# Routing work moved from a stage of its own into the events of the attention pipeline before it

### Which function is being tuned?

```python
h = h + _L0_attn_ref(_layernorm(h), wq, wk, wv, wo)     # 32 heads of 16, causal, 8 key heads
h = h + _L0_ffn_ref(_layernorm(h), gamma, beta, bases, slopes, output_scale)

# inside _L0_ffn_ref: x is the normed h, so a second layernorm follows the first
xf = ((x - mu) * rsqrt(var + eps) * gamma + beta).reshape(N, D)
slope_sign = sign(mean(spline_slopes, axis=-1))          # 64 tiles x 8 features
tile_sigs, cluster_sigs = ...                            # signs by feature; 8 tiles a cluster
best_cluster = argmax(sign(xf) @ cluster_sigs.T)
tile_idx = argmax(where(in_cluster, sign(xf) @ tile_sigs.T, -inf))
x_slice = xf[:, 8 features of tile_idx]
tile_min, tile_max = least and greatest of x_slice over all tokens of a tile
...                                                      # lookup of a spline by the place in between
return x + out
```

### Which lines change?

The route phase is gone. Its work is a list of events of the attend phase, once a sequence, between the units of the next sequence; for the last sequence they run behind the last unit. Four things are made in another way: elementwise work goes by quarters (128 tokens by 512), the signs are transposed and multiplied on TensorE with a weight matrix that holds 8 for a tile's features and 2048 for its cluster's, times the slope signs; h stays in SBUF and goes to memory once; and the sequence loop is written out in full, so that waits compare with constants. In the project phase the spreading of the slope signs over partitions falls away. The product's first event comes one step earlier.

```diff
+    weigh = f(8) * (feature // SLICE == n) + f(2048) * (feature // (SLICE * NCLUSTER) == n // NCLUSTER)
...
-        PRODUCT, PRODUCT_TAKEN = [LAG + 13 + 4 * t for t in range(NT)], [LAG + 16 + 4 * t for t in range(NT)]
-        H_STORE, H_LOAD = PRODUCT_TAKEN[-1] + 2, PRODUCT_TAKEN[-1] + 12
+        PRODUCT, PRODUCT_TAKEN = [LAG + 12 + 4 * t for t in range(NT)], [LAG + 15 + 4 * t for t in range(NT)]
+        STATS, AGGR = [n + 2 for n in PRODUCT_TAKEN], PRODUCT_TAKEN[-1] + 4
+        CENTRE = AGGR + 4
+        AGAIN, AGAIN_AGGR = [CENTRE + 4 + 2 * t for t in range(NT)], CENTRE + 13
+        SCALED = [AGAIN_AGGR + 4 + t for t in range(NT)]
+        AFFINE = [n + 2 for n in SCALED]
+        SIGN = [AFFINE[0] + 4 + 2 * t for t in range(NT)]
+        H_STORE, H_LOAD = AGAIN_AGGR, SCALED[-1] + 6
+        SIGN_TURN, SIGN_TAKEN = [SIGN[-1] + 4 + 3 * t for t in range(NT)], [SIGN[-1] + 6 + 3 * t for t in range(NT)]
+        KEY = SIGN_TAKEN[-1] + 2
+        KEYED, KEY_MAX, CHOSEN = KEY + 2, KEY + 4, KEY + 6
+        PICK, PICKED = [KEY + 8 + t for t in range(NT)], [KEY + 13 + t for t in range(NT)]
+        ENDS, SPREAD_ENDS, FOLD, BEST = KEY + 18, KEY + 20, KEY + 23, KEY + 25
...
             @block.gpsimd
...
+                def add_centred(q, t):
+                    if t == 0:
+                        pool.wait_ge(rstd_ready, q * 2 + 1)
+                    pool.tensor_scalar(centred[:, t], h[:, t], mv[0][:, t, 0:1], r[0][:, t:t + 1], ALU.subtract, ALU.mult).then_inc(centred_ready, 1)
+                    pool.wait_ge(centred_ready, q * NT + t + 1)
+                    pool.tensor_tensor(h[:, t], h[:, t], centred[:, t], ALU.add).then_inc(hn_ready, 1)
+
+                def affine(q, t):
+                    pool.wait_ge(xf_ready, q * NT + t + 1)
+                    pool.tensor_tensor(xf[:, t], xf[:, t], gamma[:], ALU.mult).then_inc(gamma_done, 1)
+                    pool.wait_ge(gamma_done, q * NT + t + 1)
+                    pool.tensor_tensor(xf[:, t], xf[:, t], beta[:], ALU.add).then_inc(affine_done, 1)
...
             @block.scalar
...
+                def take_sign(q, t):
+                    act.wait_ge(affine_done, q * NT + t + 1)
+                    act.activation(sign[:, t], xf[:, t], ACT.Sign).then_inc(sign_ready, 1)
...
+                    act.copy(sign_t[:, c], ps[PRODUCT_BANK][:]).then_inc(sign_taken, 1)
...
             @block.vector
...
+                def pick(q, t):
+                    dve.wait_ge(chosen, q + 1)
+                    dve.wait_ge(affine_done, q * NT + t + 1)
+                    dve.tensor_tensor(picked[:, t].rearrange("p (n s) -> p n s", s=SLICE), xf[:, t].rearrange("p (n s) -> p n s", s=SLICE),
+                                      keep["onehot"][:, q * NT + t].unsqueeze(2).to_broadcast([P, NTILE, SLICE]), ALU.mult).then_inc(pick_ready, 1)
...
+                           [(CHUNK_LO, lower)] + [(PRODUCT_TAKEN[t], at_tile(take_product, t)) for t in range(NT)]
+                           + [(STATS[t], at_tile(first_stats, t)) for t in range(NT)]
+                           + [(AGGR, at_last(aggregate(0))), (AGGR + 1, at_last(variance(0)))]
+                           + [(AGAIN[t], at_tile(second_stats, t)) for t in range(NT)]
+                           + [(AGAIN_AGGR, at_last(aggregate(1))), (AGAIN_AGGR + 1, at_last(variance(1)))]
+                           + [(SCALED[t], at_tile(scale, t)) for t in range(NT)]
+                           + [(KEYED, at_last(take_key)), (KEY_MAX, at_last(greatest)), (CHOSEN, at_last(choose))]
+                           + [(PICK[t], at_tile(pick, t)) for t in range(NT)]
+                           + [(PICKED[t], at_tile(gather, t)) for t in range(NT)]
+                           + [(ENDS, at_last(find_ends)), (SPREAD_ENDS, at_last(spread_ends)), (FOLD, at_last(fold)), (BEST, at_last(best))])
...
             @block.tensor
...
+                def turn_sign(q, c):
...
+                    for t in range(NT):
+                        last = pe.transpose(ps[PRODUCT_BANK][:, t * P:(t + 1) * P], sign[:, t, c * P:(c + 1) * P], ident)
+                    last.then_inc(sign_psum, 1)
+
+                def keys(q):
+                    pe.wait_ge(sign_taken, q * NT + NT)
+                    for t in range(NT):
+                        for c in range(NT):
+                            last = pe.matmul(ps[PRODUCT_BANK][:, t * NTILE:(t + 1) * NTILE], sign_t[:, c, t * P:(t + 1) * P], weigh[:, c],
+                                             start=(c == 0), stop=(c == NT - 1))
+                    last.then_inc(key_psum, 1)
...
-        phase_route(nc, carried, keep, a, scratch)
```

More of the change, by code:

```diff
@@ L107, with __init__ @@
 class Attention:
-    def __init__(self, nc, ctx, sem, name, heads, dh, shared_keys, q_planes, k_planes, sp_carried, pool_carried, banks, steps_after):
+    def __init__(self, nc, ctx, sem, name, heads, dh, shared_keys, q_planes, k_planes, sp_carried, pool_carried, banks, steps_after, sequences=1):
         self.dh, self.shared = dh, shared_keys
         self.rows = 3 * dh
-        self.heads, self.groups, self.units = heads, heads // 4, heads // 4 * len(UNITS)
+        self.heads, self.per_seq = heads, heads // 4
+        self.groups = self.per_seq * sequences
+        self.units = self.groups * len(UNITS)
         self.q_planes, self.k_planes = q_planes, k_planes
@@ L333, in attend_dve, with attend_pool @@
                 do(g)
-def attend_pool(pool, at, seq):
+def attend_pool(pool, at, seq, events=()):
     for s in steps_of(at, seq):
@@ L346, in attend_pool @@
                                channel_multiplier=-1).then_inc(at.kept, 1)
+        for late, do in events:
+            g = group_done(at, seq, s, late)
+            if g is not None:
+                do(g)
 def attend_act(act, at, ps, seq, events):
@@ L464, in phase_project @@
         nm.buffers(sb, "ln")
-        square, wo, wscale, slope_sign = (keep[n] for n in ("square", "wo", "wscale", "slope_sign"))
+        square, wo, wscale, ssign = (keep[n] for n in ("square", "wo", "wscale", "ssign"))
         ident, ones = square[:, 0], square[:, 2]
@@ L848, in _ @@
                         selection(s + 1, 1)
[L849 to L852, removed]
         keep["ended"].append(signals)
@@ L885, in phase_attend @@
         h = sb("h", [P, NT, D])
+        small = sb("small", [P, NTILE + 2 * GRID])
+        gamma = sb("gamma", [P, D])
+        beta = sb("beta", [P, D])
+        power = sb("power", [P, NT])
+        weigh = sb("weigh", [P, NT, NTILE])
+        stats, mv, ve, r = ([sb(f"{n}{i}", [P, NT, *w]) for i in range(2)] for n, w in (("stats", (6,)), ("mv", (2,)), ("ve", ()), ("r", ())))
+        centred = sb("centred", [P, NT, D])
+        xf = sb("xf", [P, NT, D])
+        sign = sb("sign", [P, NT, D])
+        sign_t = sb("sign_t", [P, NT, T])
+        key = sb("key", [P, NT, NTILE])
+        kmax = sb("kmax", [P, NT])
+        pen = sb("pen", [P, NT, NTILE])
+        picked = sb("picked", [P, NT, D])
+        ends = sb("ends", [P, 2, NT])
+        cand = sb("cand", [P, 2, NT, NTILE])
+        cmax = sb("cmax", [P, 2, NTILE])
+        consts = sem("consts")
+        pool_set = carried["set"]
         ready = sem("ready")
@@ L895, in phase_attend, with at_last, event, at_tile @@
         h_out = sem("h_out")
+        stats_ready = sem("stats_ready")
+        mv_ready = sem("mv_ready")
+        var_ready = sem("var_ready")
+        rstd_ready = sem("rstd_ready")
+        centred_ready = sem("centred_ready")
+        hn_ready = sem("hn_ready")
+        xf_ready = sem("xf_ready")
+        gamma_done = sem("gamma_done")
+        affine_done = sem("affine_done")
+        sign_ready = sem("sign_ready")
+        sign_psum = sem("sign_psum")
+        sign_taken = sem("sign_taken")
+        key_psum = sem("key_psum")
+        key_ready = sem("key_ready")
+        kmax_ready = sem("kmax_ready")
+        chosen = sem("chosen")
+        pick_ready = sem("pick_ready")
+        picked_ready = sem("picked_ready")
+        ends_ready = sem("ends_ready")
+        cand_ready = sem("cand_ready")
+        fold_ready = sem("fold_ready")
+        whole = Sequence(0, 0, first=True, last=True)
+        def at_last(do):
+            def event(g):
+                if g % at.per_seq == at.per_seq - 1:
+                    do(g // at.per_seq)
+            return event
+        def at_tile(do, t):
+            return at_last(lambda q: do(q, t))
+        def tiles(q):
+            return slice(q * NT, (q + 1) * NT)
         with nc.Block() as block:
@@ L904, in _ @@
                     load_heads(sp, at, 0, g)
-                each_sequence(sp, lambda seq: attend_sp(sp, at, seq))
+                loads = [(small, a["c_small"].partition_broadcast(P)), (gamma, a["gamma"].partition_broadcast(P)),
+                         (beta, a["beta"].partition_broadcast(P)), (weigh, a["c_weigh"])]
+                for to, of in loads:
+                    sp.dma_start(to[:], of).then_inc(consts, 16)
+                assert len(loads) == 4
```

(174 more changed lines are left out.)

192 lines of the change are left out of this document (22 added, 170 removed).

### What did one profiled run look like?

How to read it: one execution, slowest core, us unless ns; L and a number is a source line. 1 busy time by engine, 2 the same in 40 slices (tenths; PEclk the granted TensorE clock), 3 DMA queues, 4 the chain that set the end, 5 groups by cost and what they waited for, 6 DMA issues and landing times. The chain is left out here.

```text
span 3466.5 us, 45901 instructions
## 1 busy us (share of the span) xinstructions
PE 2674.2 (77%) x14144; PEld 1619.2 (47%) x14144; DVE 1899.9 (55%) x3349; ACT 946.5 (27%) x1915; POOL 928.9 (27%) x1408
## 2 busy tenths in 40 slices
PE   4666699999999800005998968999998597999998
PEld 3555455555555400003444434555554496666443
DVE  4444666666666468984787854444443385332222
ACT  2332255554555400001111102433333111222000
POOL 1110133222222234433454521221222002221232
PEclk8887699999999955557999986999999778999998
DMA  3233222222222121111333336554452523443343
GB/s 111 106 122 131 44 49 72 69 66 71 69 54 60 43 91 48 48 44 80 112 143 109 133 145 159 130 129 113 114 154 69 216 106 125 129 129 117 97 146 109
DMA packets 147805, 352.32 MB, mean 102 GB/s; under 512 B 22649, under 2 KB 35001, under 8 KB 135234
## 3 DMA queue, kind: packets, MB, share of 16 engines
q1 hardware_dynamic: 126530, 266.57, 25.4%
q0 software_dynamic: 11904, 37.76, 3.8%
q10 hardware_dynamic: 9216, 46.14, 3.7%
HBM read 204.11 MB, written 144.70 MB: 101 GB/s over the span
## 5 line engine op out<-in xcount | busy, mean ns | idle before, releaser
L301 DVE TENSOR_REDUCE c_at_mx<-c_ps 128x1 f32<-128x512 f32 (+3 forms) x704 | 438.1, 641 | 300.4 <-PE c_ps L225 292.6
L356 ACT ACTIVATE c_at_pt<-c_ps 128x512 f32<-128x512 f32 (+1 forms) x704 | 389.0, 560 | 390.8 <-PE c_ps L244 383.8
L345 POOL TENSOR_SCALAR_AFFINE_SELECT c_at_pt<-c_at_pt 128x128 f32<-128x128 f32 (+2 forms) x704 | 240.7, 346 | 646.2 <-ACT c_at_pt L356 644.9
L301 DVE TENSOR_REDUCE b_at_mx<-b_ps 128x1 f32<-128x512 f32 (+3 forms) x352 | 219.6, 640 | 310.6 <-PE b_ps L225 309.9
L225 PE MATMUL c_ps<-c_at_k,c_at_q 96*128 96x512 f32 (+3 forms) x1024 | 358.9, 404 | 0.0
L1557 PE MATMUL l_ps<-l_wqkv,l_xt 128*128 128x512 f32 x768 | 352.8, 612 | 5.4 <-ACT l_xt L1389 5.4
L244 PE MATMUL c_ps<-c_at_q,c_at_k 98*128 98x512 f32 (+1 forms) x704 | 305.8, 435 | 33.9 <-DMA c_at_q<-c_at_mxl 29.3
L356 ACT ACTIVATE b_at_pt<-b_ps 128x512 f32<-128x512 f32 (+1 forms) x352 | 195.3, 560 | 367.7 <-PE b_ps L248 358.2
L345 POOL TENSOR_SCALAR_AFFINE_SELECT b_at_pt<-b_at_pt 128x128 f32<-128x128 f32 (+2 forms) x352 | 126.1, 360 | 512.4 <-ACT b_at_pt L356 512.1
L1523 PE MATMUL l_ps<-keep_square,keep_best 128*64 128x128 f32 x2 | 0.6, 406 | 332.3 <-PEq L1095 332.3
L1557 PEld LDWEIGHTS l_ps<-l_wqkv,l_xt 128*128 128x128 f32 x768 | 146.3, 196 | 178.3 <-issue 164.5
(11 more groups left out here) (304 smaller groups left out, 5023.7 us busy)
## 6 DMA issues: line engine op xcount, KB each, us to landing
c_at_q<-q SPq DMA_DIRECT2D x192, 128.0 KB, 3.1
b_at_q<-q SPq DMA_DIRECT2D x96, 256.0 KB, 5.1
b_at_k<-k SPq DMA_DIRECT2D x96, 256.0 KB, 5.6
ye<-m_ye SPq DMA_DIRECT2D x72, 256.0 KB, 2.0
m_h<-h SPq DMA_DIRECT2D x16, 1024.0 KB, 7.3
h<-a_built SPq DMA_DIRECT2D x8, 1024.0 KB, 3.9
q<-a_qh SPq DMA_DIRECT2D x32, 256.0 KB, 2.0
q<-a_ql SPq DMA_DIRECT2D x32, 256.0 KB, 2.3
```

The costliest lines, as they stand in the source:

```text
L301: dve.tensor_reduce(to, of, AX.X, ALU.max, negate=True).then_inc(at.max, 1)
L345: pool.affine_select(diagonal, diagonal, [[0, len(heads)], [1, P]], ALU.is_ge, 0.0, base=0, channel_multiplier=-1).then_inc(at.kept, 1)
L356: act.activation(at.pt[:, x % RING, 0:w], ps[at.t_banks[x % len(at.t_banks)]][:, 0:w], ACT.Exp).then_inc(at.probs, 1)
```

### How long did it take before?

| | |
|---|---|
| time, median of 3 runs | 3469.33 us (3465.89 to 3470.7) |
| the profiled execution's own time | 3468.25 us |
| its span | 3466.5 us |
| TensorE busy | 2674.2 us, 77% |
| VectorE busy | 1899.9 us, 55% |
| ScalarE busy | 946.5 us, 27% |
| GpSimd busy | 928.9 us, 27% |
| mean granted TensorE clock | 0.862 of full speed |

### What did the forecast say?

It took TensorE to limit the attention pipeline, with the routing stage behind it leaving TensorE idle for 332.3 us. Its sum was 3469 - 279 + 51 + 35 - 5 = 3271 us, 8 times in 10 between 3225 and 3325.

### Did it help?

Change in run time: -2.6%.

The change makes the kernel faster by 2.6%: 3376.66 us, median of 4 runs (3371.54 to 3386.62), against 3468.75 us; the ratio is 0.9739, 95% interval 0.9714 to 0.9763. That is 92 us less, where 198 were forecast, and it lies above the stated range.

The account below looks back on a forecast made before the run.

Parts of the forecast that it names:

- The stage of 332 us shrinks to a tail of 53 us: Before the lookup's first matmul: 332 us of TensorE idle goes, the last sequence's serial routing of 53 us stays; 279 gained.
- TensorE's transposes and keys add 51 us: Attention pipeline, seven sequences: each adds 16 transposes at 285 ns and 16 key matmuls at 170 ns, 7.3 us; 51 us.
- VectorE's events stall TensorE for 5 us a sequence: Attention pipeline: VectorE's 20 us a sequence fits on average, but events queue with the row maxima; 5 us each, 35 us.
- GpSimd's 22 us and ScalarE's 4 fit: Attention pipeline: the routing work added to GpSimd (22 us) and ScalarE (4 us) fits; no term in the sum.
- Writing out the loop gains 5 us: Attend phase's sequence loop: unrolling counted as zero to 10 us of gain, entered as 5 us.
- The way to the slower side: Attention pipeline: every event stalls the unit chain in turn, seven sequences lengthen by over 40 us each; 3491 us; slower 0.03.

### Why the prediction missed, point by point

It forecast 3271 us from 3469; 3376.66 were measured. The main cause of the measured outcome is that the routing stage left the path and only its last sequence stayed on it: from the last row maximum to the lookup's first matmul the time fell from 369.8 to 107.0 us, by 263. And 162 us of that were lost again in the attention pipeline, which grew from 808 to 970 us, where the prediction allowed 81 (51 + 35 - 5). In the profiled executions the miss is 116 us: 81 in the pipeline, 16 in the tail behind it, 10 at the start and 9 at the end.

- **The stage of 332 us shrinks to a tail of 53 us, 279 us gained.** Right in kind, 16 us too high: 263 by the traces. (The clock of 0.50 that the prediction read beside VectorE's work in the stage is TensorE's, which did nothing there.)
- **TensorE's transposes and keys add 51 us.** Right in kind, too large. With 4 of 16 transposes and 1 of 16 key products kept, the pipeline fell by 32 us. Each key product is two matmul records, one every 112 ns, so 3.6 us a sequence where the prediction put 2.7, a figure that it read from no row; the transposes follow each other every 0.11 us, 1.8 us a sequence in place of 4.6, for 285 ns is the time of one from start to end, and not their spacing. That makes some 37 us in seven sequences, an estimate from the spacing at the full clock.
- **VectorE's events stall TensorE for 5 us a sequence, 35 us in all.** This step failed. With VectorE's statistics, scaling, pick and gather over 64 of 512 columns the pipeline shortened by 69 us, twice the term. What was missed is the second payment: TensorE's clock falls to half behind a stall (0.51 for 7 us behind one of 2.65 us). Over the pipeline the clock was 0.93 before and 0.88 after, and 0.93 again in that run; 21 of the 69 us are idle time of TensorE, less than the term, and 48 are time in which the same matmuls ran slower. A sequence took 102 us before, not the 95 against which the prediction weighed VectorE's load.
- **"GpSimd's 22 us and ScalarE's 4 fit."** For GpSimd this failed as a step, which put the cost at nothing; its size was off by little. One quarter of its centring takes 2.07 us, where the prediction used 1.15, a quarter of the add's time, for every operation; with the add (1.27), gamma (1.32) and beta (1.29) that makes 24 us a sequence with all four quarters, and 26 with the two roots. It fits on average, for GpSimd was busy 411 of 970 us, but the causal cuts that the products need stand in the same queue, and VectorE's second statistics wait for it with the row maxima behind them. With this work over 64 columns the pipeline shortened by 59 us; with VectorE's too, by 132. Moving the second statistics later gained nothing (3378.5 us): TensorE's wait went over from the row maxima to the cuts. For ScalarE the step failed by less: the transposes of the signs waited 11.1 us in the pipeline for its copies out of the one bank that they share, and this was not tried by itself. A mean load says whether work fits an engine, not whether it fits between two instructions that others wait for.
- **Writing out the loop gains 5 us.** Wrong in sign: alone on the kernel before it cost 0.31% (0.14 to 0.47), 10 us in the pipeline. What it does in the changed kernel is not shown. The parts that were tried already make up the loss (132 us of VectorE's and GpSimd's work and 32 us of matmuls, against 162), but TensorE's wait for the copies that bring the maxima into the operand of the transposed scores also fell from 29.3 to 11.6 us, so a loss of that size can be hidden in the sum.
- **Not in the prediction: the start.** The first row maximum came 10.1 us later. The trace of after has VectorE wait 15.25 us for the weight matrix, whose load is issued behind 18 loads of heads, and TensorE's first matmul waits for VectorE's product with the slope signs:

```profile
377.63 0.43 SPq L969 DMA_DIRECT2D c_weigh<-in_c_weigh  x1
382.00 0.74 DVE L1060 TENSOR_SCALAR c_weigh<-c_weigh,keep_ssign 128x64 f32<-128x64 f32 x4 [15.25 <-DMA c_weigh<-in_c_weigh]
...
382.80 0.29 PE L228 MATMUL c_ps<-c_mask_b,c_ident_b 128*128 128x128 bf16 x1 [46.34 <-DVE c_weigh L1060]
```

  This is read from the trace and was not tried by itself.
- **The way to the slower side** had every event stall the unit chain in turn. Stalls behind the events are what happened, at 23 us a sequence (162 / 7, matmuls included) and not at the 40 that it needed. The prediction gave a slower kernel 0.03; the mechanism acted all the same, in part.

The 9 us between the lookup's first matmul and the end stay open: four executions with the changed pipeline and work left out took 1918 to 1923 us there, before took 1915.

### What carries over to other kernels?

Work that is laid between the steps of a full pipeline costs by how long each piece holds up a queue in which another engine's next input stands, not by the engine's mean load: here engines busy 64% and 42% of the pipeline gave back 69 and 59 us when the added work was made short. Price a stall on TensorE with the slow matmuls behind it as well as its idle time. When a wait is moved away, look at what else stands behind the same work; while its length stays, another wait may take it over.

### What did the runs show of the hardware that was not expected?

GpSimd's operation with two scalars per partition is slower than its two-operand add. From the groups by line of after, on GpSimd:

```profile
L989 POOL TENSOR_SCALAR c_centred<-c_h,c_mv,c_r 128x512 f32<-128x512 f32 x24 | 49.8, 2074 | 0.0
L995 POOL TENSOR_TENSOR c_xf<-c_xf,c_gamma 128x512 f32<-128x512 f32 x24 | 31.6, 1318 | 0.0
...
L991 POOL TENSOR_TENSOR c_h<-c_h,c_centred 128x512 f32<-128x512 f32 x24 | 30.5, 1270 | 2.0
```

2074 ns against 1270 for one 128x512 piece, with one input tile in place of two. The adds themselves are as the Trainium skill, "GPSIMD Engine Reference", section 3.1, has them: 4497 ns for 2048 elements there, 4592 in the kernel before.

VectorE's scaling of one quarter took a median of 666 ns in after, between 529 and 1485:

```profile
L1109 DVE TENSOR_SCALAR c_xf<-c_h,c_mv,c_r x32: 529/666/1485, 565.8 to 1425.2; 128x512 f32<-128x512 f32 x32
```

In the stretch from 460 to 1220 us it took 817 ns in the mean in after, and 580 with GpSimd's work short:

```profile
L1109 DVE TENSOR_SCALAR c_xf<-c_h,c_mv,c_r 128x512 f32<-128x512 f32 x24 | 19.6, 817 | 0.0
```

```profile
L1109 DVE TENSOR_SCALAR c_xf<-c_h,c_mv,c_r 128x512 f32<-128x512 f32 x24 | 13.9, 580 | 0.0
```

The Trainium skill, "SBUF — State Buffer", section "SBUF: two separate sides", says that some VectorE operations and GpSimd's take one port pair by turns, each for a whole instruction. The spread agrees with that; no run here takes GpSimd away from this instruction alone.
